# An adjacency matrix of 5120 x 5120 laid out in memory as 16 regions, one for each DMA engine

**Profile.** The page is one execution under the profiler, slowest core; times in us unless marked ns, Lnnn a source line. Parts: engine busy times, 40 slices in busy tenths (PEclk is TensorE's granted clock), DMA queues, the critical chain, the costliest instruction groups (busy, mean ns, idle before and its releaser), DMA issues.

```text
span 335.7 us, 3360 instructions; the slowest of 8 cores (333.5 to 335.7 us)
## 1 busy us (share of the span) xinstructions
PE 271.2 (81%) x1431; PEld 128.0 (38%) x1431; DVE 73.8 (22%) x146; ACT 43.2 (13%) x98; POOL 5.5 (2%) x21
## 2 busy tenths in 40 slices
PE   0259999898899875859996685999769598999993
PEld 0144445343534221244332222633222145546673
DVE  0652666745107000000330000006000001600003
ACT  1033111210510000034000001600000044000002
POOL 2000000000000000000000000000000000000003
PEclk9997999997999998969999979799979799999998
DMA  7999999999999999999999999999999999999940
GB/s 176 306 335 325 341 343 322 339 310 350 329 327 337 336 337 322 339 342 329 339 327 344 347 344 332 329 349 320 347 334 333 320 347 333 332 330 335 339 171 23
DMA packets 8657, 106.73 MB, mean 318 GB/s; under 512 B 960, under 2 KB 1088, under 8 KB 3264
## 3 DMA queue, kind: packets, MB, share of 16 engines
q1 hardware_dynamic: 8496, 106.33, 95.2%
q10 hardware_dynamic: 144, 0.16, 0.1%
HBM read 106.32 MB, written 0.16 MB: 317 GB/s over the span
## 4 chain that ended last, share of the span: by engine, by line
PE 48%; DMA 41%; DVE 5%; ACT 4%; issue 1%; POOL 1%; POOLq 0%; DVEq 0%; ACTq 0%; SPq 0%
DMA own_ring<-slab 38%; PE ps L1944 34%; PE ps L1931 7%; PE ps L1921 3%; ACT own_turned L1740 3%; DMA own_x_and_small<-x_and_small 3%; PE ps L1972 1%; PE ps L1958 1%; DVE own_h L1827 1%; DVE own_emb L1829 1%; POOL own_h_inv L1728 1%; ACT own_wide L1748 0%; PE ps L1912 0%; PE ps L1961 0%; PE ps L1985 0%
## 5 line engine op out<-in xcount | busy, mean ns | idle before, releaser
L1944 PE MATMUL ps<-own_ring,own_emb 128*64 128x512 f32 (+1 forms) x880 | 194.7, 582 | 30.7 <-DMA own_ring<-slab 25.3
L1944 PEld LDWEIGHTS ps<-own_ring,own_emb 128*64 128x64 f32 x880 | 67.4, 141 | 136.8 <-issue 91.8
L1931 PE MATMUL ps<-own_ident,own_ring 128*128 128x128 f32 x200 | 34.6, 325 | 27.8 <-DMA own_ring<-slab 20.1
L1797 DVE COPY own_edge<-ps 128x512 f32<-128x512 f32 (+2 forms) x7 | 3.8, 540 | 200.0 <-PE ps L1958 174.9
L1931 PEld LDWEIGHTS ps<-own_ident,own_ring 128*128 128x128 f32 x200 | 25.8, 163 | 40.0 <-issue 16.8
L1740 ACT ACTIVATE own_turned<-ps 128x512 f32<-128x512 f32 (+1 forms) x55 | 28.8, 558 | 28.6 <-PE ps L1931 28.3
L1748 ACT ACTIVATE own_wide<-ps 128x512 f32<-128x512 f32 (+1 forms) x7 | 3.8, 538 | 201.3 <-PE ps L1944 201.3
L1849 DVE TENSOR_REDUCE own_greatest<-own_turned 128x1 f32<-128x5120 f32 x5 | 27.4, 5479 | 5.4 <-ACT own_turned L1740 5.4
L1972 PE MATMUL ps<-own_turned,own_edge 128*64 128x320 f32 x152 | 26.5, 434 | 0.0
L1972 PEld LDWEIGHTS ps<-own_turned,own_edge 128*64 128x64 f32 x152 | 12.8, 137 | 12.6 <-issue 8.4
L1921 PEld LDWEIGHTS ps<-own_x_and_small,own_h_t 64*128 64x128 f32 x80 | 9.5, 187 | 6.8 <-issue 6.8
(11 more groups left out here) (49 smaller groups left out, 51.0 us busy)
## 6 DMA issues: line engine op xcount, KB each, us to landing
own_ring<-slab SPq DMA_DIRECT2D x31, 2560.0 KB, 31.1
own_ring<-slab SPq DMA_DIRECT2D x8, 1280.0 KB, 31.9
own_ring<-slab SPq DMA_DIRECT2D x15, 640.0 KB, 27.8
own_ring<-slab SPq DMA_DIRECT2D x1, 1536.0 KB, 16.5
own_x_and_small<-x_and_small SPq DMA_DIRECT2D x1, 1430.0 KB, 9.7
own_ring<-slab SPq DMA_DIRECT2D x1, 1024.0 KB, 11.8
own_ring<-slab SPq DMA_DIRECT2D x1, 384.0 KB, 23.3
own_ring<-slab SPq DMA_DIRECT2D x1, 256.0 KB, 19.5
```

The lines of the kernel that those rows point to most:

```text
L1931: done = nc.tensor.transpose(k.bank(TURN_BANKS[n % 2], P, m * P), tile(u)[:, at, c:c + P], o.ident[:])
L1944: done = nc.tensor.matmul(k.bank(PANEL_BANK[panel], cols, rows=slice(D * half, D * half + D)), o.emb[:, b, :], tile(u)[:, at, q * cols:(q ...
```

**Timings so far.**

| what | value |
|---|---|
| time, median of 3 runs | 337.62 us (337.44 to 337.90) |
| profiled execution, time | 337.47 us |
| profiled execution, span of the slowest core (core 3) | 335.7 us |
| spans of the 8 cores | 333.5 to 335.7 us |
| mean granted TensorE clock of the cores | 0.948 to 0.965 |
| TensorE matmul busy | 271.2 us, 81% of the span |
| VectorE, ScalarE, GpSimd busy | 73.8, 43.2, 5.5 us |
| read from memory, one core | 106.32 MB |

**Reference program.**

```python
h = jnp.maximum(_layernorm(x, axis=-1), 0.0)              # x: 5120 x 64
u = par_u[0] * par_u[1] * (diag_u[:, None] * h_u @ W_u) + h_u
i = par_i[0] * par_i[1] * (diag_i[:, None] * h_i @ W_i) + h_i
e = jnp.concatenate([u, i], axis=0)
g = adj @ (adj.T @ e)                                      # adj: 5120 x 5120, float32
out = (g - mu) * jax.lax.rsqrt(var + LN_EPS) * ln_gamma + ln_beta + h
x = x + out
...
```

**Patch.** The eight slabs of a core become one input, `stream`, with 16 rows of REGION elements. Row e holds, for all tiles in the order in which they are loaded, the data of partitions 8e to 8e+7, one partition behind the other. A region is 6 MiB + 384 KiB + 8 KiB + 512 B long, and what the tiles leave of it is filled with zeros that nothing reads. A load takes the same stretch of columns from all 16 rows. The tiles, their order, their slots in the ring and the waits are those of before.

```diff
@@ -47,6 +47,7 @@
 SLOTS = 5
 TILE = OB * max(PANELS)
 PARTS = CORES
+ENGINES = 16
 PART = OB
 
 SMALL = 4 * D + NB + 4
@@ -91,6 +92,9 @@
 
 UNITS = units()
 PLACES = places()
+
+REGION = (6 * 2**20 + 3 * 2**17 + 2**13 + 2**9) // 4
+STREAM_AT = [P // ENGINES * sum(n * PANELS[panel] for panel, _, n in UNITS[:u]) for u in range(len(UNITS))]
 LOADED_AT = loads()
 
 FIRST = sum(used == 0 for _, _, _, used in PLACES)
@@ -1592,8 +1596,7 @@
     def __init__(self, k):
         nc, i = k.nc, k.i
         m = Memory(nc, k.buffers_at)
-        self.slab_v = [[i[f"slab{c}"][OWN * at:OWN * (at + cols)].rearrange("(p b n) -> p b n", p=P, b=OB)
-                        for at, cols in zip(PANEL_AT, PANELS)] for c in range(CORES)]
+        self.stream_v = i["stream"]
         self.x_v = i["x_and_small"]
         self.ring = [m.new(f"own_ring{r}", [P, TILE]) for r in range(SLOTS)]
 
@@ -1679,12 +1682,14 @@
                 for b in range(first, min(first + n, OB)) for q in range(CHUNKS_OF[panel])]
 
     def load_tile(sp, u):
-        panel, first, n = UNITS[u]
-        slot, _, nth, used = PLACES[u]
+        panel, _, n = UNITS[u]
+        slot, at, nth, used = PLACES[u]
+        size = n * PANELS[panel]
 
         at_least(sp, tile_used, used)
-        slab, b = first // OB, first % OB
-        sp.dma_start(tile(u), o.slab_v[slab][panel][:, b:b + n, :]).then_inc(loaded[nth][slot], 16)
+
+        runs = o.stream_v[:, STREAM_AT[u]:STREAM_AT[u] + P // ENGINES * size]
+        sp.dma_start(o.ring[slot][:, at:at + size], runs.rearrange("e (k c) -> e k c", c=size)).then_inc(loaded[nth][slot], 16)
 
     def sync_first(sp):
         sp.dma_start(o.x_and_small[:], o.x_v).then_inc(x_loaded, 16)
@@ -2149,10 +2154,16 @@
     return np.concatenate([users[c * nu:(c + 1) * nu], items[c * ni:(c + 1) * ni]])
 
 
-def by_panel(slab):
-
-    panels = [slab[:, at:at + cols].reshape(OB, P, cols) for at, cols in zip(PANEL_AT, PANELS)]
-    return np.concatenate([np.swapaxes(panel, 0, 1).reshape(-1) for panel in panels])
+def by_engine(slabs, first):
+
+    units = []
+    for panel, block, n in UNITS:
+        slab, b, at = slabs[(first + block // OB) % CORES], block % OB, PANEL_AT[panel]
+        unit = slab[b * P:(b + n) * P, at:at + PANELS[panel]].reshape(n, ENGINES, P // ENGINES, PANELS[panel])
+        units.append(unit.transpose(1, 2, 0, 3).reshape(ENGINES, -1))
+
+    units.append(np.zeros((ENGINES, REGION - sum(unit.shape[1] for unit in units)), np.float32))
+    return np.concatenate(units, axis=1)
 
 
 def by_partition(slabs, first):
@@ -2168,7 +2179,6 @@
     given = {short: np.ascontiguousarray(inputs[name]) for name, short in WHOLE.items()}
     adj, x, diag = ([slab_of(users, items, c) for c in range(CORES)] for users, items in (
         (given["adj"][:NU], given["adj"][NU:]), (given["x"][:NU], given["x"][NU:]), (given["diag_u"], given["diag_i"])))
-    adj = [by_panel(slab) for slab in adj]
     in_maps = []
     for core in range(CORES):
         one = dict(given)
@@ -2178,8 +2188,7 @@
                                             + [by_partition(diag, core)[:, :, 0]]
                                             + [np.tile(given[name], (P, 1)) for name in ("par_u", "par_i")], axis=1)
         one["place"] = np.eye(CORES, dtype=np.float32)[core]
-        for c in range(CORES):
-            one[f"slab{c}"] = adj[(core + c) % CORES]
+        one["stream"] = by_engine(adj, core)
         in_maps.append(one)
     nc = bacc.Bacc("TRN2", target_bir_lowering=False, num_devices=1)
     build_program(nc, {name: a.shape for name, a in in_maps[0].items()})
```

**Forecast.** The prediction took the transfer stream to bound the kernel, with only its rate able to change: 337.6 - 1.3 us for 0.4% more rate, about 336.3 us, with a range of 330.5 to 340.0 us.

**After the run.** The kernel now needs 47.5% more time.

The changed kernel takes 498.03 us (median of 4 runs, 496.94 to 501.41) where the kernel before takes 337.76 us beside it: 1.475 times as long, 95% interval 1.470 to 1.480. All eight cores are alike, with spans of 489.9 to 496.1 us in the profiled execution.

A forecast was written before the change was run, and what follows sets the result against it.

The forecast's parts named there:

- the second one of the prediction: Tile loads: bytes, tiles, destinations, waits, arithmetic and partition runs stay; only where runs lie in memory moves, so only rate changes.
- the price of the change: Whole stream: 0.4% more rate if the stagger removes some engine collisions, 1.3 us, nearly all of it showing.
- the transfer stream bounds the kernel: Behind the first few microseconds: 16 DMA engines busy to the stream's end, 106.33 MB at 310 to 350 GB/s a slice.
- 1% of rate is worth 3.2 us: Whole stream: 106.33 MB take 323.2 us at 329 GB/s, 317.4 at 335, 313.7 at 339.
- a stagger of the regions would give 0.4% more rate: Tile loads from sixteen regions at staggered addresses: fewer collisions between engines, 1.3 us less.
- The way to the other side: Sixteen distant regions on each of several cores share memory worse: 329 GB/s throughout, about 343 us; slower by over 0.2%: 0.27.

**Why the prediction was wrong.**

The main cause, as far as the runs show it: the rate of the stream depends on which partitions of SBUF (the core's own memory, which holds the ring) the 16 DMA engines write at the same time, and the change altered that. The stream fell from 329 to 339 GB/s to 213 to 216, and with it the time went from 337.8 to 498.0 us. Where the data lies in memory had no visible part in it: two other layouts with the same form of transfer took 495.1 and 496.1 us.

The step that failed is the second one of the prediction: that destinations stay as they are and only the places of the runs in memory move. From it came the price of the change: the rate could move only by how engines collide or share memory, up by 0.4% or down to 329 GB/s at worst. Every byte does land where it landed before. But bytes and places do not fix the rate, as the runs below show; the form of the transfer counts too, most likely because it decides which partitions the engines write together. Before, memory and SBUF both counted 128 partitions outermost. Now the source reads 16 x 8 x run, as the diff's last rearrange says, and by the change's intent engine e takes the eight neighbouring partitions 8e to 8e+7 one after the other. The prediction named bytes, destinations, waits and the length of a run, and left out which partitions are written together.

The runs that show it, each executed once, against 498 us for the change and, where no other number is given, 338 to 339 us for the kernel before:

- With regions of another length, 496.1 us; with the tiles compact in memory again but the form of the transfer kept, 495.1 us. Neither the one other pitch nor the shorter distance brought the rate back.
- With a three-dimensional source that has 128 outermost, 335.2 us, beside 330.0 us for the kernel before on that chip. The third dimension is not what cost 160 us.
- With the kernel before, its memory and its form untouched, but each tile loaded as partitions 0 to 63 and then 64 to 127, 508.2 us (330.0 us on that chip), with 210 and 216 GB/s in two long windows. The loss comes without the change's layout and form.
- With the regions and the form of the change, but all data sent into partitions 32 to 95, 363.2 us: 207 to 228 GB/s in the first 27 us, when the small inputs and partitions 0 to 31 and 96 to 127 were loaded, then 319 to 335 in all windows from 80 us to 345 us. The products are taken over data that is only partly renewed, but the stream has all its bytes. It has as many transfers of the same size as the run in halves, so neither size nor number made that one slow. The 24 us over the 339.1 us of the kernel before go with 3.9 MB more to load and a shorter ring; they were not taken apart.

The traces also hold the time of every DMA packet. A packet of 20 KB, a partition's run in a full tile, took under 0.8 us in 39% of the cases before (core 3; the shortest 0.76 us, the median 0.89). After the change none took under 1.27 us, 99% took 1.3 to 1.65 us, and the mean of 1.53 us is twice the shortest time of before. In the run into partitions 32 to 95 (core 1) the 192 packets that filled the other partitions took 1.50 us at the median and none under 0.8; from 60 us on 36% took under 0.8 us again. So nearly every packet of the change went as if two shared what one can have alone. That they share an entrance of SBUF is an argument, not seen in a record.

The Trainium skill, SBUF — State Buffer, section Door 1: The DMA port swizzle, gives a list that fits this: 16 ports, partitions 0 to 3 and 32 to 35 on one, 4 to 7 and 36 to 39 on another, and so on, so that partitions 0 to 63 reach only 8 ports, with some 218 GB/s as their limit. The 210 to 216 GB/s of the run in halves agree. By that list, partitions 32 to 95 reach all 16 ports, and the run into them agrees as well. If the engines take their eight partitions in step, engines 0 and 4 both write to the port of partitions 0 to 3 and 32 to 35 and then both to the next, and half the ports lie idle: an estimate from the list of some 218 GB/s, where 213 to 216 were measured. The Trainium skill, DMA: Bandwidth & Descriptors, section The descriptor swizzle, says that in a transfer of 128 partitions each engine writes partitions of one port only, which would be the kernel before. The records here name no engine and no partition beside a packet, so neither split is seen directly; what is shown is that the rate and the packet times change with the partitions.

The other steps, one by one:

- That the transfer stream bounds the kernel was right: the DMA engines' packets fill 98.0% of the span, the rate in two long windows fell by factors of 1.54 and 1.57, and the time rose to 1.475 times, with a faster end of the stream. (Its rate a slice before was 306 to 350 GB/s from the second slice on, not 310 to 350.)
- That 1% of rate is worth 3.2 us near 335 GB/s was tested by no run; a rate lower by a third is not such a step. TensorE's waits for tiles rose from 45.4 to 161.0 us, and its slower matmuls with the tiles (681 ns on average instead of 582, at a lower granted clock, 0.76 instead of 0.96 from 60 to 100 us) fell into time in which the stream was the limit.
- That a stagger of the regions would give 0.4% more rate was not borne out: with the regions, and each transfer into partitions 32 to 95, the core ran at 319 to 335 GB/s in the windows behind the first 80 us, no better than the 329 to 339 of before. That run has a shorter ring, so a gain of a few tenths of a per cent is not ruled out.
- The way to the other side, regions that share memory worse, 343 us, named the wrong cause and the wrong size. It took 329 GB/s, the lower of two windows of the kernel before, as the floor; but a floor read from one shape of transfer says nothing of another shape.

What stays open is one run in between: with the change's transfers cut into windows of partitions 32 to 95, 0 to 31 and 96 to 127, the kernel took 484.5 us, where the estimate from the list of ports was 425. The rate of one core began at 250 and fell to 207 GB/s, another core kept 243 to 272. How engines that fall out of step meet at the ports was not followed further. Nor was there a run that keeps the 16 regions and gives each engine eight partitions of one port, which would have tested the account of the ports directly.

**What to carry to other kernels.**

When the layout of an input in memory changes, compare the shape of the transfer on both sides first, above all its outermost count: equal bytes, packets and destinations gave 213 to 216 GB/s here instead of 329 to 339, most likely because other partitions are written together. Keep 128 partitions outermost on both sides of a large load; where data must be regrouped, put the new dimension inside the partition, as the run did that took 335.2 us. When a stream is busy throughout but slower at every stage alike, with unchanged packets, look at the times of the single packets and at the transfer's form before the addresses in memory. A longer issue alone is no sign: 580 ns went with a fast stream, 537 ns with a slow one.

**What the runs showed of the hardware.**

Loading a tile as two transfers of 64 partitions, 0 to 63 and 64 to 127, instead of one of 128 made 330.0 us into 508.2 us, with 210 and 216 GB/s where the kernel before has 329 and 339; the bytes and their places stayed, the issues doubled. 64 partitions are not slow as such: into 32 to 95 alone, with transfers of the same size, the stream ran at 319 to 335 GB/s.

A packet of 20 KB took 0.76 us at the shortest and 0.89 us at the median in the kernel before, and 1.3 to 1.65 us in 99% of the cases in the change, at 8496 packets and 106.33 MB in both.
